# Reordering TensorE's work around the output projection in a fused Perceiver block: state products, numerator and the ninth key's scores

## The edit

On TensorE, `back_kv` moves from behind both halves of the values to between them, and `back_num` from behind the output projection to ahead of it. The ninth key's scores become a function of their own, `score9`, that runs behind `q_half(t + 1, 0)` and not ahead of the other scores; in the last step it takes the place of one of eight filler matmuls. VectorE's order follows: `back_state` ahead of `drain_values`, `back_lin` ahead of `back_x1`, `take_score9` behind `b_xn_low` and `front_norm`. The load of the next keys also waits for the ninth key's scores.

```diff
@@ sync
                 if t + 2 < TILES:
                     sp.wait_ge(s["sc_filled"], t + 1)
+                    sp.wait_ge(s["sc9_filled"], t + 1)
                     load_keys_t(t + 2)
@@ tensor, scores(t)
                 pe.wait_ge(s["qt_by_dve"], JOBS * (t + 1))
-                if t >= 2:
-                    pe.wait_ge(s["state_set"], TB * (t - 1))
-                for k in range(KD):
-                    for b in range(TB):
-                        last = mm(ps_x[b * NQ:(b + 1) * NQ, 0:1],
-                                  qt[:, k, b * NQ // QG:b * NQ // QG + 2, :, 0].rearrange("p g h -> p (g h)"),
-                                  keys_t[:, t % 2, k, b, NKV - 1:NKV], start=(k == 0), stop=(k == KD - 1))
-                last.then_inc(s["sc9_filled"], 1)
                 if t >= 1:
                     pe.wait_ge(s["x1_set"], t)
...
+            def score9(t):
+                (the same lines)
@@ tensor, step(t)
                 q_half(t + 1, 0)
+                score9(t)
                 transpose_scores(t)
...
                 value_half(t, 0)
+                if u >= 0:
+                    back_kv(u)
                 value_half(t, 1)
                 if u >= 0:
-                    back_kv(u)
+                    back_num(u)
                 out_job(t)
-                if u >= 0:
-                    back_num(u)
@@ tensor, last_step(t)
                 pe.wait_ge(s["state_set"], TB * u)
-                keep_clock(8, pairs[0][0])
+                score9(t)
+                keep_clock(7, pairs[0][0])
                 transpose_scores(t)
@@ vector, step(t)
-                take_score9(t)
                 take_scores(t)
                 if u >= 0:
                     b_xn_low(u)
                 if 1 <= t < TILES - 2:
                     front_norm(t + 2)
+                take_score9(t)
                 softmax_off(t)
...
-                drain_values(t)
                 if u >= 0:
                     back_state(u)
+                drain_values(t)
                 if t == 0:
                     wqkv_low()
-                back_x1(t)
                 if u >= 0:
                     back_lin(u)
+                back_x1(t)
                 back_norm(t)
```

More of the change, by code:

```diff
@@ L416, in scores @@
                 last.then_inc(s["sc_filled"], 1)
+            def score9(t):
+                if t >= 2:
+                    pe.wait_ge(s["state_set"], TB * (t - 1))
+                for k in range(KD):
+                    for b in range(TB):
+                        last = mm(ps_x[b * NQ:(b + 1) * NQ, 0:1],
+                                  qt[:, k, b * NQ // QG:b * NQ // QG + 2, :, 0].rearrange("p g h -> p (g h)"),
+                                  keys_t[:, t % 2, k, b, NKV - 1:NKV], start=(k == 0), stop=(k == KD - 1))
+                last.then_inc(s["sc9_filled"], 1)
             def transpose_scores(t):
```

## What the kernel has to compute

```python
# cross attention: 32 batches x 32 queries, 257 keys, 16 heads of 64
q, k, v = split_heads(x @ Wq), *split_heads(context @ Wkv)
mask = j_idx % n_q == i_idx          # query i sees keys i, i+32, ..., so 8 keys; query 0 also key 256, the ninth
attn = softmax(where(mask, q @ k.T * scale, -max))
x = x + (attn @ v) @ Wout + bout     # "out" is this projection
# linear self attention: 16 heads of 16
vk  = einsum('bhlp,bhld->bhpd', vpad, relu(rope(rmsnorm(k))))   # "kv", kept masked as "state"
res = einsum('bhpd,bhld->bhlp', vk, relu(rope(rmsnorm(q))))     # "num"
attn = res[..., :-1] / (res[..., -1:] + 1e-6)                   # "lin"
x = x + rmsnorm(attn @ Wout.T + bout)
# feed forward: activations quantised row by row, ternary weights
x = x + einsum('bsi,oi->bso', x_dq, w) + bias
```

## The kernel as it stood

| | before |
|---|---|
| median of 3 runs | 266.81 us |
| the profiled execution's own time | 267.7 us |
| its span in the profile | 265.9 us |
| TensorE matmul busy | 244.0 us, 92% of the span |
| VectorE busy | 177.7 us, 67% |
| ScalarE busy | 89.2 us, 34% |
| GpSimd busy | 71.9 us, 27% |
| TensorE's share of the chain that ended last | 68% |
| second half of the values in that chain, one step | 1.75 us |
| granted TensorE clock | 9 of 9 tenths in all 40 slices |

### Profiler output for the unedited kernel

The page is one execution under the profiler, slowest core; times in us unless marked ns, Lnnn a source line. Parts: engine busy times, 40 slices in busy tenths (PEclk is TensorE's granted clock), DMA queues, the critical chain, the costliest instruction groups (busy, mean ns, idle before and its releaser), DMA issues.

```text
span 265.9 us, 8708 instructions
## 1 busy us (share of the span) xinstructions
PE 244.0 (92%) x3745; PEld 217.8 (82%) x3745; DVE 177.7 (67%) x442; ACT 89.2 (34%) x208; POOL 71.9 (27%) x130
## 2 busy tenths in 40 slices
PE   6979889879989999999999998999999979988884
PEld 5978878769889989899899987999989867866652
DVE  2265626765478776887588655976697747865985
ACT  2324440346024610563046503471156203511210
POOL 3010011482015601380128100550137011901341
PEclk9999999999999999999999999999999999999999
DMA  6918998941231041304040314004000000000001
GB/s 196 363 25 334 305 362 214 353 172 47 114 108 57 2 161 51 135 0 163 2 158 22 123 40 156 25 4 161 2 22 4 0 2 2 22 2 4 17 2 39
DMA packets 9925, 26.42 MB, mean 99 GB/s; under 512 B 1152, under 2 KB 6560, under 8 KB 7840
## 3 DMA queue, kind: packets, MB, share of 16 engines
q1 hardware_dynamic: 9888, 25.87, 28.4%
HBM read 24.82 MB, written 1.05 MB: 97 GB/s over the span
## 4 chain that ended last, share of the span: by engine, by line
PE 68%; DMA 12%; DVE 8%; issue 5%; SPq 4%; POOL 1%; ACT 1%; POOLq 0%; DVEq 0%
PE ps_s L498 10%; PE ps_s L412 6%; PE pair1a L486 5%; PE pair1a L387 5%; PE pair1b L486 4%; PE pair0a L387 4%; PE pair1a L460 4%; PE pair0b L359 3%; PE pair0a L359 3%; DMA keys_t<-in_ctx_t 3%; DMA wv<-in_wv 3%; DMA packed<-in_packed_t 3%; DMA wk<-in_wk_t 3%; PE pair0a L460 2%; PE pair0b L460 2%
## 5 line engine op out<-in xcount | busy, mean ns | idle before, releaser
L498 PE MATMUL ps_s<-wo,att 128*128 128x256 f32 x128 | 29.7, 385 | 0.0
L498 PEld LDWEIGHTS ps_s<-wo,att 128*128 128x128 f32 x128 | 23.7, 190 | 3.9 <-issue 0.2
L1344 POOL TENSOR_TENSOR b_var<-b_mv,ln_eps 128x1 f32<-128x1 f32 x8 | 1.5, 191 | 90.3 <-DVE b_mv L985 90.3
L741 ACT ACTIVATE b_xn_hi<-ps_z 128x256 fp32r<-128x256 f32 x8 | 3.1, 384 | 64.7 <-PE ps_z L332 64.7
L412 PE MATMUL ps_s<-qt,keys_t 128*32 128x64 f32 x1024 | 19.3, 229 | 3.7 <-issue 3.5
L412 PEld LDWEIGHTS ps_s<-qt,keys_t 128*32 128x32 f32 x1024 | 18.1, 151 | 4.2 <-issue 3.9
L387 PE MATMUL pair1a<-q_sb,wk 64*128 64x128 f32 x128 | 18.2, 283 | 3.1 <-DVE qt L912 2.7
L387 PEld LDWEIGHTS pair1a<-q_sb,wk 64*128 64x128 f32 x128 | 15.4, 187 | 5.5 <-issue 4.6
L387 PE MATMUL pair1b<-q_sb,wk 64*128 64x128 f32 x128 | 18.5, 285 | 0.0
L460 PE MATMUL pair0b<-prob_t,keys 64*128 64x128 f32 x128 | 18.4, 284 | 0.0
L460 PE MATMUL pair1b<-prob_t,keys 64*128 64x128 f32 x128 | 17.9, 280 | 0.0
(11 more groups left out here) (213 smaller groups left out, 694.4 us busy)
## 6 DMA issues: line engine op xcount, KB each, us to landing
keys_t<-in_ctx_t SPq DMA_DIRECT2D x8, 1028.0 KB, 6.5
keys<-in_ctx_k SPq DMA_DIRECT2D x8, 1024.0 KB
wq<-in_wq SPq DMA_DIRECT2D x2, 512.0 KB, 4.5
wk<-in_wk_t SPq DMA_DIRECT2D x1, 1024.0 KB, 7.7
wv<-in_wv SPq DMA_DIRECT2D x1, 1024.0 KB, 8.0
wo<-in_wo SPq DMA_DIRECT2D x1, 1024.0 KB, 10.0
out<-x SPq DMA_DIRECT2D x8, 128.0 KB, 1.7
sw_raw<-in_swqkv_t SPq DMA_DIRECT2D x1, 768.0 KB, 9.4
```

Of the source, the lines that this page charges most:

```text
L498: last = mm(ps_s[:, 0:D], att[:, c, :], wo[:, c, :], start=(c == 0), stop=(c == HP - 1))
L741: return nc.scalar.activation(o, i, ACT.Copy)
L1344: g.tensor_tensor(mean, src, eps[:, 0:n], ALU.add).then_inc(s[mean_s], 1)
```

## Expected

TensorE's own nearly gapless stream was taken to bound the kernel where the change acts. Waits for x1 of 3.3, about 0.2 and 0.45 us gave +3.9 us, less 0.8 us: +3.1 us, 269.9 us, range 266.6 to 271.8.

## On the chip

Slower: a run takes 2.1% more time than it did.

The change made the kernel slower: 272.69 us (median of 4 runs, 270.8 to 273.13) against 267.08 us before (median of 4, 264.9 to 268.22), a ratio of 1.0206 with a 95% interval of 1.0124 to 1.0288.

The account below looks back on a forecast made before the run.

Parts of the forecast that it names:

- first reason: Between output projection and next scores, TensorE idles some 0.65 us for x1; five full junctions (tiles 1 to 5) give 3.3 us.
- two end terms: Waits for x1 at the first junction, about 0.2 us, and at the one into the last step, 0.45 us.
- Num and the ninth scores cost the same elsewhere: Both groups, moved from between output projection and scores, were to take unchanged time at their new places.
- the sum: Waits for x1 over all junctions: 3.3 us for five full ones, about 0.2 and 0.45 at the ends; +3.9 us.
- the state products fit under the second half of values: Four state products take 1.48 us, within the second half's 1.75 us, so num should hardly wait.
- credit of 0.8 us for waits for issue: Part of the scores' 3.5 us of issue waits may return after a 0.65 us pause; 0.8 us taken off.
- The rival named in the prediction: Issue gaps vanish, -3.5 us, and x1 waits cost only 0.45 us a junction: about 265.8 us; no separate chance given.

## Looking back

### Why the prediction was wrong

The main cause: both num (16 matmuls) and the ninth key's scores (16 matmuls) used to run while VectorE made x1 from the output projection's bank, a time that TensorE has to spend anyway before the next scores may write that bank. The change took both out of it. The scores still start as late behind the output projection's start (4.35 us before, 4.40 us after), and both groups became paid work elsewhere. Measured in a step, from one tile's first half of the values to the next tile's, which took 28.09 us before: +0.6 us for num, +0.6 us for the ninth scores, +0.17 us for kv, 1.36 us in all. A second, unused num put into the time of x1 left the step at 29.46 us against 29.45 us.

Point by point:

- The direction, slower, was right, and so was its first reason, that TensorE would stand idle while x1 is made. The prediction priced this at 0.65 us between a middle tile's output projection and the next scores. Measured: 0.68 us each time, 4.7 us in seven waits against 0.2 us in one before; counted, as the prediction did, from where the next group had started (3.65 us behind the output projection's start) to the scores (4.40 us), it is 0.75 us. The two end terms were sized less well: at the first such place the prediction took 0.2 us, and the idle time grew from 0.24 to 0.68 us; at the last it took 0.45 us, and the step grew by 0.60 us.
- The step that failed: "Num and the ninth scores cost the same elsewhere." Between the output projection and the scores, num took 0.49 us and the ninth scores 0.21 us, counted from start to start. At their new places num takes 0.60 us (128.91 to 129.51), and the ninth scores lengthen the stretch behind q's first half by 0.50 us (2.01 to 2.51). That is 0.40 us a step which the sum lacked, most of it for the ninth scores. Put right behind the other scores, next to their own tile shape, they took 0.20 us again.
- Kv between the halves of values was priced at nothing. The second half took 1.90 us and not 1.75 us, 0.15 us a step, about 0.9 us over tiles 1 to 6. Both misses are of one kind: a group was priced by its own row, when its price depends on its neighbours. Together, 0.75 + 0.40 + 0.15 = 1.30 us; the middle steps grew by 1.28 to 1.44 us each, where the sum had 0.65 us.
- That the state products fit under the second half of values held: they end at 128.58 us (128.15 + 0.43), num starts at 128.91 us, and no wait of num is listed.
- The credit of 0.8 us for waits for issue was too small. TensorE's matmuls waited 4.5 us for issue before and 0.9 us after; behind tile 1's first half of values the chain held gaps of 0.79, 1.32 and 1.40 us before, and one of 0.93 us after, 2.6 us less. In these two traces this hid a third of the loss: without it the span would have grown by about 7.6 us (5.0 + 2.6), not 5.0 us.

So the forecast of +3.1 us fell short of the measured +5.6 us, and 272.69 us lies above the range's end of 271.8 us. That the miss is no larger is partly luck: the steps cost about twice what the sum had for them, and gaps that happened to be missing from the later trace gave some of it back. The rival named in the prediction, gaps that vanish, did mostly happen (2.6 us of its 3.5 us); to win it also needed waits for x1 of 0.45 us, where 0.68 us was measured, and the unchanged price of the moved groups.

What stays open: why the waits for issue shrank. They differ by kernel, 4.5, 2.3 and 3.9 us in the three where the scores and the ninth scores run without a pause between them, and 0.6 to 1.2 us in the other five. With one trace each this was seen, not tested, and part of it may be scatter from run to run: single runs of the kernel before took between 264.02 and 275.19 us. Open too is why the scores start 4.39 to 4.40 us behind the output projection's start in the five kernels where the ninth scores are not directly ahead of them, and 4.30 to 4.36 us in the three where they are. And the dearer places were compared by moving groups, not by changing a tile shape alone.

### What to carry to other kernels

Where an engine must wait for a bank's reader, work put between its last write and its next is free up to the length of that wait (0.60 us of work in a wait of 0.68 us, here). Before moving work out of such a place, put something else of like length there, or count the moved work in full at its new place. And price a small group of matmuls by the edges that it makes: 16 matmuls of tile shape 128 x 32 cost 0.20 us beside their like and 0.50 us between groups of 128 x 128, and splitting a run of 128 x 64 tiles with another shape cost 0.15 us.

### What the runs showed of the hardware

- The same sixteen matmuls had three prices in this kernel: nothing on the path in the time of x1, 0.20 us next to their own tile shape, 0.50 us between groups of another.
- A burst of 128 matmuls of 64 columns, which takes about 2.3 us, sometimes breaks with a gap of 0.8 to 1.5 us in which no semaphore is waited for. There were three such gaps in the trace before and none in the scores after, one of 0.93 us right behind them. Whether the order of the work decides this was not tested, but with such gaps totals alone mislead about what one part of a change costs.
